# First loads, spills and statistics of an attention and feed-forward kernel reordered

### What is the reference?

```python
xn = _layernorm(x)
latent = xn @ Wc_down
q = latent @ Wq_up                      # 16 heads of 64
k, v = split(latent @ Wkv_up)           # one head of 64 each
att = softmax(causal(q @ k.T / 8))
s = (att @ v) @ Wc_proj
g = silu((silu(xn @ wg.T) * (xn @ wu.T)) @ wd.T)
return x + s * g
```

### Which lines change?

- The x rows -4 to 3 are issued first, then weights in the order wkv, wc, gate/up 0, wq, gate/up 1, gate/up 2; x rows 4 to 6 are issued only once wq has landed.
- GpSimd does its memsets ahead of the weight loads.
- Statistics become a stream of their own, apart from the normalization; each `xn` and each early copy of a transposed tile goes to ScalarE or VectorE, by the planner's estimate.
- The inverse root is one power, so 4 steps take the place of 12 (2 of 10 in later batches).
- The feed-forward no longer waits for `teff`; the sources of `teff` lie in `kT` instead of `h_sb`.
- The first 8 gate/up tiles are not spilled in block 0. They are loaded with the cast again in block 1 and spilled there.
- Casting weight loads are placed in GpSimd's order when their slot is expected to be free; `wproj` is issued behind gate/up tile 8.
- The planner's estimate of transfers is replaced (rates, landing time, sharing between the queues).

```diff
-LANDING = 3000.0
+LANDING = 1500.0
+LATER = 8
+TWICE = 8
-    RATE = 240.0
+    RATE = 305.0
+    FIRST = 275.0
+    CAST = 860.0
...
     load_x(-4)
     load_x(-3)
     t_id = p.load("sync", ("ident",), 48, "ident")
+    load_x(-2)
+    load_x(-1)
+    load_x(0)
...
+    load_x(3)
...
     t_wkv = p.load("gpsimd", ("wkv",), 256, "wkv")
     t_wc = p.load("gpsimd", ("wc",), 2048, "wc")
-    load_x(-2)
-    load_x(-1)
...
+    first_gu[0] = p.load("gpsimd", ("gu", 0), 1024, "fg0")
     t_wq = p.load("gpsimd", ("wq",), 2048, "wq")
-    for j in range(7):
-        load_x(j)
-
-    t_cst = p.step("gpsimd", ("const",), 2100.0, sem="const")
+    first_gu[1] = p.load("gpsimd", ("gu", 1), 1024, "fg1")
+    first_gu[2] = p.load("gpsimd", ("gu", 2), 1024, "fg2")
+    p.hold("sync", ("wq",))
+    load_x(4)
+    load_x(5)
+    load_x(6)
...
+            k = 4 if j0 < 4 * PRO else 2
+            a = p.step("gpsimd", ("newton", j0, n), [205.0] * k, [agg], "ln", by=k, name=("rstd", j0))
...
+            if j < 4 * PRO and sooner("scalar", 1010.0, "vector", 760.0, [root_tok[j], xn_free[j % 4]]):
...
+    def cast_gu(n):
+        return n < FM + TWICE
+
+    def keeps_gu(n):
+        return TWICE <= n < FM + TWICE
...
     def keep_gu(n):
-        if n < FM:
+        if keeps_gu(n):
...
-                yield lambda: max(own_ready(b), ready(gu_tok.get(n)), bank_t(), 0.0 if len(teff_tok) == 2 else INF)
+                yield lambda: max(own_ready(b), ready(gu_tok.get(n)), bank_t())
...
-        load_gu(0)
-        yield lambda: ready(x_tok.get(2))
-        load_gu(1)
-        yield lambda: ready(x_tok.get(5))
-        load_gu(2)
+        yield lambda: 0.0
+        yield lambda: 0.0 if LATER in gu_tok else INF
         t_wp[0] = p.load("gpsimd", ("wproj",), 4096, "wproj")
...
-                g_eng.tensor_scalar(y.bitcast(I32), var.bitcast(I32), -0.5, float(MAGIC), ALU.mult,
-                                    ALU.add).then_inc(S["ln"])
...
-                for it in range(2):
...
+                g_eng.tensor_tensor(rstd[:, js], var, half_neg[:, 0:n], ALU.pow).then_inc(S["ln"])
```

More of the change, by code:

```diff
@@ L50 @@
 SL_L = 40.0
-LANDING = 3000.0
+LANDING = 1500.0
+LATER = 8
+TWICE = 8
+ASK = 0.0
 SHORT = 5
@@ L94, in __init__ @@
         self.T = {k: 0.0 for k in self.order}
-        self.dma_t = {"sync": 0.0, "gpsimd": 0.0}
+        self.moving = {"sync": deque(), "gpsimd": deque()}
+        self.left = {"sync": None, "gpsimd": None}
+        self.clock = 0.0
     def expect(self, engine, cost, after=()):
@@ L118, in step, with hold, move @@
         return ev
+    def hold(self, engine, key):
+        self.order[engine].append(("hold", key))
+        self.T[engine] = max(self.T[engine], self.at[key].t)
     def load(self, engine, step, kb, sem, after=()):
[L121 to L125, removed]
+        t = self.expect(engine, 60.0 if engine == "sync" else 700.0, after)
         self.order[engine].append(step)
         n = self.count[sem] = self.count.get(sem, 0) + 16
-        ev = self.at[step] = Event(sem, n, self.dma_t[engine] + LANDING)
-        return ev
+        ev = self.at[step] = Event(sem, n, INF)
+        self.moving[engine].append((t + 900.0, kb * (1024.0 if engine == "sync" else self.CAST), ev))
+        self.move()
+        return ev
+    def move(self):
+        clock, live = self.clock, {k: list(q) for k, q in self.moving.items()}
+        left = dict(self.left)
+        turn = {k: 0 for k in live}
+        while any(turn[k] < len(live[k]) for k in live):
+            at = {k: live[k][turn[k]][0] for k in live if turn[k] < len(live[k])}
+            if min(at.values()) > clock:
+                clock = min(at.values())
+            on = [k for k in at if at[k] <= clock]
+            if len(at) == len(on) and len(on) == len(live):
+                self.clock, self.left = clock, dict(left)
+                for k in live:
+                    for i in range(turn[k]):
+                        self.moving[k].popleft()
+                    live[k], turn[k] = list(self.moving[k]), 0
+            for k in on:
+                if left[k] is None:
+                    left[k] = live[k][turn[k]][1]
+            rate = (self.FIRST if clock < 35e3 else self.RATE) / len(on)
+            dt = min([left[k] / rate for k in on] + [at[k] - clock for k in at if k not in on])
+            clock += dt
+            for k in on:
+                left[k] -= dt * rate
+                if left[k] < 1.0:
+                    live[k][turn[k]][2].t = clock + LANDING
+                    left[k] = None
+                    turn[k] += 1
 def make_plan():
@@ L160, in load_x @@
         x_tok[j] = p.load("sync", ("x", j), 512, f"x{q}", [x_free.get(q)])
+    t_id = t_hv = t_mk = t_wkv = t_wc = t_wq = None
+    t_cst = p.step("gpsimd", ("const",), 3400.0, sem="const")
+    first_gu = {}
     load_x(-4)
@@ L164, in make_plan @@
     t_id = p.load("sync", ("ident",), 48, "ident")
+    load_x(-2)
+    load_x(-1)
+    load_x(0)
+    load_x(1)
+    load_x(2)
+    load_x(3)
+    t_hv = p.load("sync", ("halves",), 64, "halves")
+    t_mk = p.load("sync", ("mask",), 64, "mask")
     t_wkv = p.load("gpsimd", ("wkv",), 256, "wkv")
     t_wc = p.load("gpsimd", ("wc",), 2048, "wc")
-    load_x(-2)
-    load_x(-1)
-    t_hv = p.load("sync", ("halves",), 64, "halves")
-    t_mk = p.load("sync", ("mask",), 64, "mask")
+    p.before["gu", 0] = []
+    first_gu[0] = p.load("gpsimd", ("gu", 0), 1024, "fg0")
     t_wq = p.load("gpsimd", ("wq",), 2048, "wq")
-    for j in range(7):
-        load_x(j)
-    t_cst = p.step("gpsimd", ("const",), 2100.0, sem="const")
+    p.before["gu", 1] = []
+    first_gu[1] = p.load("gpsimd", ("gu", 1), 1024, "fg1")
+    p.before["gu", 2] = []
+    first_gu[2] = p.load("gpsimd", ("gu", 2), 1024, "fg2")
[3 more added lines that the diff above has]
+    load_x(6)
     p.step("scalar", ("table",), 1300.0)
@@ L214, in gen_teff @@
             teff_tok.append(ev)
-        h_free.append(mm)
     xn_tok = {}
@@ L220, in make_plan @@
     tp_done = set()
[L222 to L226, removed]
-            yield lambda: 0.0
[L228 to L238, removed]
+    ln_batches = [(-4, 2), (-2, 2), (0, 2), (2, 2)] + [(4 * g, 4) for g in range(1, NG)]
@@ new lines, in make_plan, with sooner, ln_stats @@
+    root_tok = {}
+    def sooner(a, ca, b, cb, after):
+        at = ready(*[ev for ev in after if ev is not None])
+        return max(p.T[a], at) + ca + p.LATE[a] < max(p.T[b], at) + cb + p.LATE[b]
+    def ln_stats():
+        for j0, n in ln_batches:
+            agg = None
+            for j in range(j0, j0 + n):
+                yield lambda j=j: max(ready(x_tok.get(j)), ready(nrm_tok.get(j - 8)) if j >= 4 else 0.0)
+                p.step("vector", ("stat0", j), 608.0, [x_tok[j], nrm_tok.get(j - 8)])
+                yield lambda: 0.0
+                b2 = p.step("vector", ("stat1", j), 608.0, [], "stat1")
+                agg = p.step("vector", ("aggr", j), 150.0, [b2], "stat")
+            yield lambda: 0.0
+            k = 4 if j0 < 4 * PRO else 2
+            a = p.step("gpsimd", ("newton", j0, n), [205.0] * k, [agg], "ln", by=k, name=("rstd", j0))
+            for j in range(j0, j0 + n):
+                root_tok[j] = p.at["rstd", j] = a
@@ L239, in ln_tiles, with ln_rows @@
+    def ln_rows():
+        for j in range(-4, 4 * NG):
+            yield lambda: ready(root_tok.get(j)) if j < 0 or j - 4 in tp_done else INF
+            if j < 4 * PRO and sooner("scalar", 1010.0, "vector", 760.0, [root_tok[j], xn_free[j % 4]]):
+                w = p.step("scalar", ("xn", j), 1010.0, [root_tok[j], xn_free[j % 4]], "xn_a")
             else:
-                w = p.step("vector", ("xn", j), 760.0, [a, xn_free[j % 4]], "xn_v")
+                w = p.step("vector", ("xn", j), 760.0, [root_tok[j], xn_free[j % 4]], "xn_v")
@@ L251, in ln_tiles @@
                     load_x(nxt)
[L253 to L259, removed]
     xnT_free = [[]]
@@ L285, in gen_own @@
             tp_done.add(j)
-            own_tok[g] = p.step("scalar", ("xT", j), 910.0, [mm], f"read{b}", name=("own", g))
+            on_a = sooner("scalar", 910.0, "vector", 608.0, [mm])
+            own_tok[g] = p.step("scalar" if on_a else "vector", ("xT", j), 910.0 if on_a else 608.0, [mm],
+                                f"read{b}", name=("own", g))
             give(b, [own_tok[g]])
@@ L297, in gen_group @@
             tp_done.add(j)
-            ev = p.step("scalar" if g < PRO else "vector", ("xT", j), 910.0 if g < PRO else 608.0,
+            on_a = g < PRO and sooner("scalar", 910.0, "vector", 608.0, [mm] + xnT_free[0])
+            ev = p.step("scalar" if on_a else "vector", ("xT", j), 910.0 if on_a else 608.0,
                         [mm] + xnT_free[0], f"read{b}", name=("xnT", j))
@@ L377, in gen_q @@
         bnd_free[par] = a
-    gu_tok = {}
+    gu_tok = dict(first_gu)
     gu_free = [None] * WR
@@ L385, in make_plan, with gen_asked @@
     gub_tok = {}
+    asked = deque()
+    def gen_asked():
```

(70 more changed lines are left out.)

### What did one profiled run look like?

The page is one execution under the profiler, slowest core; times in us unless marked ns, Lnnn a source line. Parts: engine busy times, 40 slices in busy tenths (PEclk is TensorE's granted clock), DMA queues, the critical chain, the costliest instruction groups (busy, mean ns, idle before and its releaser), DMA issues.

```text
span 1414.3 us, 46422 instructions; the slowest of 8 cores (1396.3 to 1414.3 us)
## 1 busy us (share of the span) xinstructions
PE 1343.7 (95%) x17945; PEld 806.2 (57%) x18080; DVE 630.3 (45%) x1114; ACT 1196.2 (85%) x1262; POOL 351.1 (25%) x569
## 2 busy tenths in 40 slices
PE   3789999999999999999999999999999999999997
PEld 2455566556656665656655655555655555555554
DVE  3566677776766363542523333323313333323223
ACT  3365777768798989899899899899899989999996
POOL 3234444443353321211203221100103210000021
PEclk9778899999999999999999999999999999999999
DMA  9955646978795532132333232122133422221120
GB/s 210 219 133 140 173 122 146 202 184 217 218 234 143 181 106 76 64 118 76 106 115 112 83 128 69 54 76 76 50 125 121 135 69 76 76 62 47 46 91 38
DMA packets 63366, 166.86 MB, mean 118 GB/s; under 512 B 7408, under 2 KB 13808, under 8 KB 63024
## 3 DMA queue, kind: packets, MB, share of 16 engines
q1 hardware_dynamic: 52416, 132.55, 29.3%
q0 software_dynamic: 10736, 31.33, 12.6%
HBM read 153.50 MB, written 33.55 MB: 132 GB/s over the span
## 4 chain that ended last, share of the span: by engine, by line
PE 85%; DMA 7%; issue 3%; DVE 3%; POOL 1%; ACT 1%; another core or an unknown queue 0%; POOLq 0%; DVEq 0%; SPq 0%; ACTq 0%
PE ps L1110 22%; PE ps L1096 20%; PE ps L1081 19%; PE ps L1124 11%; PE ps L1243 4%; DMA wq_sb<-wq 2%; PE ps L1205 2%; PE ps L1155 2%; DMA wgub<-wgu_sb 2%; PE ps L1191 2%; PE ps L1166 2%; PE ps L1173 1%; DMA xt<-xb 1%; DMA wdr<-wd 1%; DMA wgu_sb<-wgu 1%
## 5 line engine op out<-in xcount | busy, mean ns | idle before, releaser
L1313 ACT ACTIVATE p_sb<-ps,nbias 128x1024 bf16<-128x1024 f32 (+1 forms) x1024 | 1056.7, 1129 | 124.5 <-PE ps L1081 118.6
L1110 PE MATMUL ps<-own_f,wgu_sb 128*128 128x512 bf16 x1536 | 402.1, 387 | 1.6 <-issue 0.5
L1096 PEld LDWEIGHTS ps<-vaug,p_sb 128*128 128x128 bf16 x8192 | 306.6, 97 | 134.2 <-issue 74.7
L1096 PE MATMUL ps<-vaug,p_sb 128*128 128x65 bf16 x8192 | 359.5, 194 | 4.7 <-POOL p_sb L1705 2.8
L1081 PE MATMUL ps<-qT,kT 64*128 64x256 bf16 (+2 forms) x4352 | 326.4, 269 | 2.2 <-DVE xnT L1399 0.6
L1081 PEld LDWEIGHTS ps<-qT,kT 64*128 64x128 bf16 x4352 | 166.0, 94 | 186.0 <-issue 161.9
L1705 POOL TENSOR_TENSOR p_sb<-p_sb,mask_sb 128x512 bf16<-128x512 bf16 x61 | 72.2, 1184 | 575.1 <-ACT p_sb L1313 575.1
L1110 PEld LDWEIGHTS ps<-own_f,wgu_sb 128*128 128x128 bf16 x1536 | 127.5, 99 | 120.3 <-issue 36.9
L1124 PE MATMUL ps<-wdr,h_sb 128*128 128x512 bf16 x687 | 185.9, 379 | 9.9 <-issue 3.3
L1556 DVE COPY g_sb<-ps 128x512 f32<-128x512 f32 x96 | 66.3, 690 | 187.5 <-PE ps L1110 187.2
L1320 ACT ACTIVATE t_sb<-g_sb 128x512 f32<-128x512 f32 x96 | 61.3, 639 | 46.5 <-DVE g_sb L1556 45.7
(11 more groups left out here) (113 smaller groups left out, 974.1 us busy)
## 6 DMA issues: line engine op xcount, KB each, us to landing
wgu_sb<-wgub SPq DMA_DIRECT2D x72, 512.0 KB, 3.3
xt<-xb SPq DMA_DIRECT2D x57, 512.0 KB, 6.6
wdr<-wdb SPq DMA_DIRECT2D x72, 256.0 KB, 4.3
wgu_sb<-wgu POOLq DMA_DIRECT2D x24, 512.0 KB, 8.7
wgub<-wgu_sb SPq DMA_DIRECT2D x24, 512.0 KB, 7.9
out<-acc_sb POOLq DMA_DIRECT2D x29, 256.0 KB, 3.3
wdr<-wd POOLq DMA_DIRECT2D x24, 256.0 KB, 8.8
wdb<-wdr SPq DMA_DIRECT2D x24, 256.0 KB, 7.5
```

Of the source, the lines that this page charges most:

```text
L1096: mm = eng.matmul(ps[:, c:c + 65], pv[:, blk * 128:(blk + 1) * 128], vaug[:, t + tt, 0:65], start=first and i == 0, stop=last and tt == 1, ...
L1110: mm = eng.matmul(bank(b), wgu[:, s, a, k, :], own_f[:, :, k, :], start=k == 0, stop=k == DK - 1)
L1313: act_eng.activation(dst, src, AF.Exp, bias=nbias[:, e % 2, hg // 2:hg // 2 + 1], scale=0.125).then_inc(S["exp"])
```

### How long did it take before?

| what | before |
|---|---|
| median of three runs | 1407.98 us |
| profiled execution, span of the slowest core | 1414.3 us |
| spans of the 8 cores | 1396.3 to 1414.3 us |
| TensorE matmul busy | 1343.7 us, 95% |
| ScalarE busy | 1196.2 us, 85% |
| VectorE busy | 630.3 us, 45% |
| GpSimd busy | 351.1 us, 25% |
| DMA bytes | 166.86 MB |

### What was expected?

Transfers were taken to bound 30 to 80 us, TensorE the time after about 80 us. About 10 us idle filled plus 2 before 30 us, less 2 for memsets and second fetch: 10 us off 1408, 1398 us; range 1387 to 1409.

### What happened to the run time?

Change in run time: +1.2%.

The kernel became slower: 1.0117 times the kernel before, 95% interval 1.0103 to 1.0131, some 16 us. Its undisturbed runs took 1423.81 to 1425.43 us against 1405.94 to 1410.04 us; the plain medians over all six runs (1458.18 and 1409.43 us) contain executions in which a whole die ran at a lower clock, which the ratio leaves out.

The account below looks back on a forecast made before the run.

Parts of the forecast that it names:

- some 10 us of it filled: Transfer-bound stage from 30 to 80 us: of TensorE's 16.2 us idle, about 10 us would be filled with work.
- 2 us of the idle start: Before 30 us: about 2 us of TensorE's idle time would be filled.
- some 3 us for memsets ahead of the weight loads: Kernel start: memsets now standing before the first weight loads would cost some 3 us.
- about 1 us for fetching eight gate/up tiles a second time: Eight gate/up tiles fetched again in full precision, where the DMA share is already 0.81: about 1 us cost.
- Whatever it loses before that reaches the end nearly one for one: TensorE is the limit after about 80 us, busy 96.8 of 100 us after 300 us, so earlier losses reach the end.
- The power saves about 3 of 4.5 us per batch: Between aggregate and scaled mean: eight of twelve GpSimd steps removed, about 3 us of 4.5 per batch.
- The strongest way to the other side: Denser early TensorE work keeps granted clock about 0.8 some 60 us longer, costing 12 us: 1411 us; chance of slower 0.14.

### Why was the prediction wrong?

The prediction was 1398 us; the kernel came out 1.17% slower than before.

**TensorE idle 16.2 us between 30 and 80 us because transfers bound that stage; some 10 us of it filled, and 2 us of the idle start.** The stage was gained, but not in these parts. Between 30 and 80 us TensorE worked 40.7 us instead of 33.8, so 6.9 us were filled. The start lost: TensorE was busy 6.7 to 8.2 us in the first 30, where it had been 9.1 to 9.8. What brought the gain near the forecast is the clock, which the sum had not counted on the gaining side: by 90 us core 1 had been busy for 6.0 us more, but had done 57.2 us of full-clock matmul work against 44.0 (busy time times granted clock in stretches of 1 us), as its granted clock in that stretch was 1.00 instead of 0.89. That 13.2 us won came out near the forecast is luck in part.

**Costs: some 3 us for memsets ahead of the weight loads and about 1 us for fetching eight gate/up tiles a second time, of which the sum took off 2.** The two prices add up to 4, so the sum took off less than its own terms. The first weight load was issued at 3.95 us instead of 1.58; the memsets and the x rows that now go first were not separated as reasons for the slower start. The second fetch shows no cost that could be measured: five of its eight loads fall between 520 and 549 us, where TensorE works all but 0.03 us of 100, and with the whole of it undone, and the order made anew, the kernel was still 1.011 times the kernel before.

**"Whatever it loses before that reaches the end nearly one for one."** This is the step that failed, since it was taken for gains too: it holds only while the stages behind keep their pace. The sum had no term for the transfers that the change puts off. Those are the main cause of the measured outcome. They cost TensorE 12.6 to 16.1 us of idle time between 90 and 120 us, on all eight cores, where the kernel before had at most 0.6, and more behind 120 us.

First, the 4 MB load of wproj (the output projection's weights) moved from behind gate/up tile 2 (50.6 us) to behind gate/up tile 8 (94.4 us). At 50.6 us it met none of the x rows behind it: it had landed at 74.4 us, and the next row was issued at 78.6. At 94.4 us it meets x row 12, one of the rows with only four rotating places (`XR = 4`), which can't be fetched far ahead. VectorE, in order, stood 14.4 us before that row's statistics, and TensorE 13.5 us behind it. With wproj issued 11 us earlier and all other order kept the longest wait on a core was 5.1 to 7.7 us and the kernel took 1.0066 times the time before instead of 1.0117; with wproj issued 8 us later, at 102.8 us, the wait was at most 3.8 us and the ratio 1.0058. So moving this one load gives back 0.5 to 0.6%, 7 to 8 us, and the later place does so although TensorE then waits 2.1 to 5.7 us for wproj itself on seven cores. The diff showed the move and the kernel the four places; the prediction read neither against the other.

Second, the rest is lost behind 120 us. Between 120 and 500 us VectorE waited for x rows 3.0 to 11.1 us per core before and 8.3 to 15.2 us in the changed kernel; TensorE was idle 6.2 to 14.2 us per core before and 10.6 to 18.8 us after, and on the slower core of each pair dips of the granted clock cost 2.3 to 4.4 us more. With wproj at 102.8 us a loss of 0.58% was left; with x rows 16 to 63 halved in that kernel and in the kernel before, it was 0.08%: transfers carry it. That was shown on the kernel with wproj later; that the changed kernel's own rest is the same is argued, not shown. The planner's new constants alone are not it: with the old ones the ratio was 1.0114, although TensorE's idle time between 90 and 120 us fell to 3.6 to 6.6 us and VectorE's waits for x rows between 120 and 500 us to 0 to 5.8 us. So shorter waits for x rows do not by themselves give a shorter time in another order. Which transfer in particular costs, and why one core of a pair is hit harder, stays open.

**The power saves about 3 of 4.5 us per batch.** About 2.3: the first step began at 45.39 us and the last ended at 49.76 before; now a batch of two takes from 40.36 to 42.42 us. It is right in kind and did not matter at the end.

**The strongest way to the other side: a granted clock of 0.8 for 60 us longer costs 12 us, 1411 us** (1398 and 12 are 1410). The direction came true by another way. The clock was better than before until the stall: between 60 and 100 us it was 1.00 on all cores, where it had been 0.83 to 0.87 on six cores and 0.79 on two. The rows that the prediction read are of core 6, one of these two. In the changed kernel the clock of core 6 fell to 0.50 at 43 us, after TensorE had stood for 2 us, and again in the stall.

### What carries over to other kernels?

Time won in a first stage is kept only if what was put off does not meet something that can't wait: for every load that a change delays, look at what is issued within a few microseconds of its new place, and whether an engine that works in order has a step on that data next. Rows with few rotating places are the ones that can't be fetched ahead, so a bulk weight should not be issued right in front of them. A place behind them has its own limit, the weight's first use. A stretch where the DMA share is low (0.40 between 60 and 80 us here) would be the first to try; no run here did. When a fixed order is made by a planner, test one placement by moving one step and keeping the rest: making the order anew with other constants took 6.5 to 12.5 us per core off the first stall and left the time where it was.

### What did the runs show of the hardware?

Casting loads on GpSimd's queue took 78.9% of the DMA engines' time for 3.00 MB landed (26.3% per MB), the plain loads beside them 12.0% for 0.86 MB (14.0% per MB). Here a landed megabyte of a cast from f32 to bf16, for which two are read, took 1.9 times the engines' time of a plain one, and the plain ones progress slowly beside it. With wproj 11 us sooner the same sum over 93 to 118 us gives 58.2% for 2.31 MB and 29.0% for 2.62 MB, 2.3 times.

One core of each pair takes longer than the other: 5 to 8 us before, 10 to 14 us after the change, 10 to 16 us with wproj later, and 3 to 9 us with that and x rows 16 to 63 halved. It is not always the same one: in pair 6 and 7 of the changed kernel it was core 6 in one execution (1422.9 against 1410.7 us) and core 7 in another (1423.8 against 1413.1). With the wait comes a loss of clock: core 6 and its pair mate, core 7, in one stretch of the changed kernel:

```profile
226.00:231.00 5.00, 4.61 (x25) 1.86 (x24) 1.30 (x3) 2.64 (x3) 0.11 (x1) 0.66 1.04 342
226.00:231.00 5.00, 4.33 (x71) 2.69 (x71) 2.50 (x5) 2.99 (x4) 2.94 (x4) 1.00 0.20 65
```

Core 6 had worked 0.20 of the 2 us before 226 us.

The stretches of core 6 of the changed kernel around the stall, same columns, show the clock:

```profile
104.00:108.00 4.00, 0.00 (x0) 0.00 (x0) 0.00 (x0) 1.81 (x2) 1.01 (x1) 1.00 0.87 164
108.00:112.00 4.00, 0.00 (x0) 0.00 (x0) 0.00 (x0) 0.00 (x0) 0.00 (x0) 0.50 0.95 174
112.00:116.00 4.00, 0.00 (x0) 0.00 (x0) 0.08 (x1) 0.00 (x0) 0.00 (x0) 0.50 0.90 171
116.00:120.00 4.00, 2.65 (x37) 2.68 (x38) 3.83 (x7) 0.00 (x0) 1.89 (x1) 0.50 0.98 264
120.00:124.00 4.00, 4.00 (x33) 2.11 (x31) 1.29 (x4) 2.61 (x3) 0.64 (x1) 0.79 0.78 317
```

TensorE stood from 103.8 us to 117.4. The granted clock was still 1.00 (2.4 GHz) up to 108, then 0.50 (1.2 GHz) through to 120 and 0.79 in the mean of the stretch after it. So a stall costs more than its length: the first matmuls behind it run at the lower clock (eight transposes took 1.01 us instead of 0.61).

The power on GpSimd took 0.72 us for two columns and 1.04 us for four, the small steps it stands beside 0.20 to 0.23 us.
